# A transformer block with attention maxima run ahead: lead of eleven key tiles instead of twelve, with the split and the turn one key tile later

### What is the reference?

```python
mod = (_silu(c) @ wmod).reshape(4, 6, 1, -1)
sa, ca, ga, sb, cb, gb = (mod[:, n] for n in range(6))      # ga, gb kept at least 0.25 from 0
h = _layernorm(x) * (1 + ca) + sa
q, k, v = split(h @ Wq.T), split(h @ Wk.T + bk), split(h @ Wv.T)      # 16 heads of 8
attn = softmax(einsum('bhqd,bhkd->bhqk', q, k) / sqrt(8), axis=-1)
x = x + ga * (merge(einsum('bhqk,bhkd->bhqd', attn, v)) @ Wo.T + bo)
h = _layernorm(x) * (1 + cb) + sb
g, u = fp4_linear(h, w_gate), fp4_linear(h, w_up)
x = x + gb * fp4_linear(_silu(g) * u, w_down)
```

### What does the change do?

The lead goes from twelve key tiles to eleven. So 22 instead of 24 units run before the first scores, and the last unit of the next step is multiplied in key tile 4 of a step instead of key tile 3. The split moves from key tile 4 to 5 and the turn from 5 to 6. The K projection of chunk 2, which had the place (0, 6, 0), goes to (0, 5, 0). In step 0 of the prologue the split still follows unit 15 and the turn unit 18.

```diff
-LEAD = 12
+LEAD = 11
@@ misc(i, kt, at)
-            if kt == 5 and at == 0 and i + 1 < STEPS:
+            if kt == 6 and at == 0 and i + 1 < STEPS:
                 return ("nmT", i + 1)
             if kt == 2 and at == 0 and i > 0:
                 return ("N", i - 1)
             if c + 2 < NCH:
-                places = ((0, 4, 0), (0, 6, 0), (0, 7, 0), (1, 0, 0)) if c == 0 else ((0, 0, 1), (0, 1, 1), (0, 3, 1), (0, 7, 1))
+                places = ((0, 4, 0), (0, 5, 0), (0, 7, 0), (1, 0, 0)) if c == 0 else ((0, 0, 1), (0, 1, 1), (0, 3, 1), (0, 7, 1))
                 if here in places:
                     return (("pT", "k", "q", "v")[places.index(here)], c + 2)
@@ side(i, kt, at)
                 if at == 0 and kt == 3 and i > 0:
                     n_recip(i - 1)
-                if at == 0 and kt == 4 and i + 1 < STEPS:
+                if at == 0 and kt == 5 and i + 1 < STEPS:
                     m_split(i + 1)
```

### Where does the old version spend its time?

One profiled execution on the slowest core, in us unless ns is written; L12 is line 12 of the kernel. 1 busy time (PEld: TensorE's weight loads), 2 busy tenths in 40 slices (PEclk: granted clock), 3 DMA queues, 4 the chain that ended last, 5 costly groups with the idle time before them and its releaser, 6 DMA issues.

```text
span 902.3 us, 14117 instructions
## 1 busy us (share of the span) xinstructions
PE 831.8 (92%) x5050; PEld 336.9 (37%) x5050; DVE 755.2 (84%) x1017; ACT 658.4 (73%) x1304; POOL 361.5 (40%) x370
## 2 busy tenths in 40 slices
PE   5599899999999999999999999999999999999975
PEld 3243333333333433344333433344333433334444
DVE  6497997888898789987898789887898889895776
ACT  6016677878878788877878788777877787787841
POOL 2001153153583627634583627534581528433000
PEclk9559999999999999999999999999999999999976
DMA  3910300041113001041113001041110000000000
GB/s 112 272 34 2 118 24 13 25 130 48 36 48 106 25 2 37 13 129 48 48 49 106 13 1 37 14 129 36 48 48 13 13 19 19 13 2 1 25 1 23
DMA packets 33228, 42.53 MB, mean 47 GB/s; under 512 B 3908, under 2 KB 18696, under 8 KB 33160
## 3 DMA queue, kind: packets, MB, share of 16 engines
q1 hardware_dynamic: 33160, 41.65, 15.8%
HBM read 22.24 MB, written 18.87 MB: 46 GB/s over the span
## 4 chain that ended last, share of the span: by engine, by line
PE 72%; DVE 17%; ACT 6%; issue 3%; DMA 1%; SPq 0%; POOL 0%; DVEq 0%; POOLq 0%; ACTq 0%
PE ring L504 27%; PE o_ps L411 24%; DVE nm L1235 10%; PE ring L411 9%; PE ring L408 5%; ACT prob L911 5%; PE mx L467 4%; ACT osb L752 1%; PE mx L411 1%; DMA kparts<-prob 1%; PE ring L528 1%; DVE hsc L1335 1%; DMA kop<-kparts 0%; DVE hmax L1330 0%; DVE qop L1178 0%
## 5 line engine op out<-in xcount | busy, mean ns | idle before, releaser
L1235 DVE TENSOR_REDUCE nm<-mx 128x1 f32<-128x1024 f32 x512 | 613.3, 1215 | 113.3 <-PE mx L467 107.7
L911 ACT ACTIVATE prob<-ring 128x512 f32<-128x512 f32 x992 | 529.3, 602 | 115.8 <-PE ring L504 111.5
L467 PE MATMUL mx<-kop,qop 62*128 62x512 f32 x1024 | 397.0, 466 | 17.7 <-DMA kop<-kparts 8.7
L504 PE MATMUL ring<-qop,kop 64*128 64x512 f32 x992 | 373.3, 452 | 15.1 <-ACT prob L911 12.7
L411 PE MATMUL o_ps<-prob,vst 128*9 128x512 f32 (+1 forms) x2112 | 270.1, 583 | 12.5 <-ACT osb L752 11.2
L504 PEld LDWEIGHTS ring<-qop,kop 64*128 64x128 f32 x992 | 162.7, 185 | 278.2 <-ACT prob L911 233.6
L467 PEld LDWEIGHTS mx<-kop,qop 62*128 62x128 f32 x1024 | 170.6, 191 | 52.3 <-DVE nm L1235 36.2
L411 PEld LDWEIGHTS o_ps<-prob,vst 128*9 128x9 f32 x2112 | 32.2, 88 | 88.9 <-ACT prob L911 49.2
L1072 POOL TENSOR_TENSOR attn<-nsb,rden 128x128 f32<-128x128 f32 x31 | 12.7, 409 | 128.2 <-DVE rden L1250 128.2
L1085 POOL TENSOR_SCALAR tg<-gc 128x352 f32<-128x352 f32 x24 | 33.3, 1388 | 20.2 <-DVE gc L1343 20.2
L752 ACT ACTIVATE shift<-ring 32x128 f32<-32x128 f32 x32 | 8.6, 267 | 41.5 <-PE ring L408 41.1
(11 more groups left out here) (178 smaller groups left out, 789.5 us busy)
## 6 DMA issues: line engine op xcount, KB each, us to landing
qop<-qparts SPq DMA_DIRECT2D x64, 128.0 KB, 3.8
kop<-kparts SPq DMA_DIRECT2D x32, 256.0 KB, 3.9
kparts<-parts SPq DMA_DIRECT2D x14, 512.0 KB, 3.6
qparts<-parts SPq DMA_DIRECT2D x14, 512.0 KB, 4.7
xin<-in_L_attn_x SPq DMA_DIRECT2D x8, 256.0 KB, 3.3
qop<-shift SPq DMA_DIRECT2D x128, 4.0 KB
xres<-in_L_attn_x SPq DMA_DIRECT2D x8, 256.0 KB, 2.8
out<-res SPq DMA_DIRECT2D x7, 256.0 KB, 2.6
```

The costliest lines, as they stand in the source:

```text
L467: last = nc.tensor.matmul(mxbank(("mx", u))[:, half * 512:(half + 1) * 512], qop[rows, 2 * g + v, q * P:(q + 1) * P].bitcast(F32R), kop[ro ...
L504: nc.tensor.matmul(free(("st", i, kt, idx))[:, :], kop[at:at + SROWS, 2 * g + r // 2, kt * P:(kt + 1) * P].bitcast(F32R), qop[at:at + SROW ...
L911: nc.scalar.activation(prob[:, kt % 2, head(i, kt, idx), :], ps[:, :], ACT.Exp, scale=SCALE).then_inc(s_emp, 1)
L1235: v.tensor_reduce(nm[:, j % 2, col:col + 1], mxbank(("mx", u))[:, :], AX_X, ALU.max, negate=True).then_inc(s_mxe, 1)
```

### How long did it take before?

| | before |
|---|---|
| time, median of 3 runs | 903.71 us (903.36 to 903.93) |
| profiled execution: time, span | 904.05 us, 902.3 us |
| PE busy | 831.8 us, 92% |
| DVE busy | 755.2 us, 84% |
| ACT busy | 658.4 us, 73% |
| POOL busy | 361.5 us, 40% |
| maxima matmul, L467 | 1024 of 466 ns mean |
| scores matmul, L504 | 992 of 452 ns mean |
| maxima reduction, L1235 (DVE) | 512 of 1215 ns mean |
| mean granted clock of TensorE | 0.961; 0.50 from 40 to 70 us, 0.71 from 70 to 71 us, 1.00 behind it |

### Did it help?

The kernel now needs 0.87% more time.

The changed kernel takes 911.56 us (median of 4 runs, 909.55 to 913.63) against 903.82 us (903.36 to 903.96, 4 runs) of the kernel before beside it: 1.0087 times as long, 95% interval 1.0059 to 1.0114. The forecast was 904.6 us with a range of 902.4 to 907.2. The profiled execution of the changed kernel is its fastest, 909.55 us with a span of 907.8 us, 5.5 us above the span before.

What follows compares the result with a forecast made beforehand. The prediction took TensorE, 92% busy, to bound the steps; 903.7 - 0.6 + 1.5 + 0.3 = 904.9 us, taken down to 904.6 because part of a stall may fall in waits TensorE has anyway; range 902.4 to 907.2.

Steps and rivals of the forecast that it cites:

- the turn, the copy and the DMAs are all that may be lost: Before each next step's first scores: turn, ScalarE's copy and four small DMAs must land; losses 1.5 us plus 0.3 us.
- DVE's 84%: In the steps: DVE is 84% busy, beside TensorE, which at 92% busy bounds them.
- the slack of the shift is used up: Group 3 steps: 2.8 us of slack goes, as the shift lands at 463.1 to 463.4 plus signal, scores at 463.25.
- about ten steps tight at 0.15 us each: Of 31 steps, those without a down projection, gate and up or V projection behind the turn lose 1.5 us in all.
- 0.3 us for the first shift: At the first shift, three units instead of five stand behind its turn, which may cost 0.3 us.
- two units fewer ahead of the first scores save 0.6 us net: At the kernel's start, two maxima units fewer precede the first scores; with the cost at the end, -0.6 us.
- 1.3 us at the start: Before the first scores: 2.54 us are freed, worth about 1.3 us because scores there run at clock 0.50.
- 0.7 us at the end: At the end, one more key tile carries maxima: at most 1.9 us, mostly beside scores, so about 0.7 us lost.
- the clock may rise earlier with the earlier scores: Rival, from the start on: shift lands in time everywhere, 2.54 less 0.7 us is kept, 901.9 us; chance of faster 0.13.

### Why was the prediction wrong?

The main cause first. The change moved DVE's split of the maxima from key tile 4 to key tile 5. In the steps of group 3 that place already holds three scale instructions and a running GpSimd multiply. The split, 0.21 us in its old place, takes 0.89 us there, DVE reads no maximum for 2.2 us, and TensorE waits 0.98 us for a buffer of maxima instead of 0.17. Each of six such steps takes 24.6 us instead of 23.7: 5.3 us of the 5.5 us between the two spans. With a lead of twelve and the split and the turn late, putting the split back to key tile 4 in all groups took the time from 913.34 to 906.02 us, and putting it back in group 3 alone to 907.47 us.

- **That the turn, the copy and the DMAs are all that may be lost.** This was the step that failed. The forecast's losses were only those of the shift's landing; the split on DVE, which the diff moves as well, was in no term. DVE's 84% was named and not followed into the stage: in group 3 its list of instructions in key tile 5 would have shown the scales, and GpSimd's list a multiply about every microsecond. The trace before held the lengthening itself, in group 2, where it costs nothing: the split began at 429.35, 0.36 us behind a GpSimd multiply of 0.94 us, and took 0.60 us.
- **That the slack of the shift is used up, with about ten steps tight at 0.15 us each, and 0.3 us for the first shift.** The mechanism was right: with a lead of twelve and the turn alone late, twelve steps waited for their shift, and the kernel took 906.02 us, 2.3 us more than before, against 1.5 us forecast. The parts were sized otherwise. In the first two chunks four steps of that kernel wait 0.72 to 0.91 us (0.43 to 0.89 in the changed one); 0.5 us of such a wait is that the scores are released 4.5 us behind the turn and not 4.0. In group 3 a wait of 0.3 us costs the step at most 0.06 us, likely because TensorE had waits there anyway. The first shift was waited for by 0.61 us in the changed kernel. The Trainium skill, page "Perfetto Trace Analysis", section "DMA Instruction — HWDGE (DVE, Sync)", says that the semaphore is written by a last descriptor once the data's write is confirmed, and that the instruction's own window holds no data movement. The trace agrees in the delay: the last of the four issues in the changed kernel began at 135.52 and the scores that it released at 137.35, 1.8 us later, though an issue itself takes 0.64 us.
- **That two units fewer ahead of the first scores save 0.6 us net, 1.3 us at the start less 0.7 us at the end.** Both terms were too cautious in size: where only the lead differs, with split and turn late in both, the first copy of sums comes 2.0 us earlier and step 30 takes 0.24 us more, and the times are 911.56 us against 913.34 (the ranges overlap). But the gain hangs on what stands behind it: against the kernel before, the shift waits of the first chunks took the 2.1 us back by the sixth step. With the lead of eleven, the turn in its old place and the split half a key tile later than before, the kernel took 904.90 us against 903.72 (ratio 1.0014, interval 1.0005 to 1.0024): not a saving, and spread over 3.6 us where the kernel before spreads over 1. Its profiled run, the fastest, was 0.7 us shorter than before; of the 2.7 us gained at its start, 1.2 us went in the group-3 step of chunk 0, where the split met GpSimd multiplies and the turn waited 1.11 us for it.
- **That the clock may rise earlier with the earlier scores and make the kernel faster.** The granted clock did leave 0.50 3 us earlier, within 67 to 68 us, in the profiled run; in five profiled kernels with a lead of twelve it left it between 69 and 72 us. It did not make the kernel faster, as the rest cost more. In the changed kernel with the split of group 3 put back to key tile 4, whose first scores waited 2.18 us for their shift, it left 0.50 only at 70 to 71 us, so the gain depends on that landing.
- **The range.** 902.4 to 907.2 us held no stall bigger than a few tenths per step. The changed kernel's runs spread over 4 us. The profile of its fastest run has no stretch at the lower clock between 68 and 860 us, but a kernel with the same waits shows some: with a lead of twelve and split and turn late, the clock was 0.50 for some 3.5 us behind a 0.98 us wait and the step 1.1 us longer, twice in one execution. That such stretches and a later rise of the clock make the slower runs of the changed kernel, up to 913.63 us, is likely: the mean granted clock was 0.964 and 0.963 in its two faster runs (909.55 and 910.15 us) and 0.961 in the two slower (912.97 and 913.63). No profile of the slower runs exists, so it is not shown.

What the split met on GpSimd is named by the Trainium skill, page "SBUF — State Buffer", section "Who interferes with whom": a DVE instruction in a two-port mode and a GpSimd instruction exclude each other over one pair of ports, for the length of a whole instruction, and the one that starts first has it. The trace agrees in its times: GpSimd's multiply ran from 459.00 to 459.93 and the split, begun at 459.07, ended at 459.96. With no GpSimd instruction beside it the split took 0.16 to 0.18 us, and also in group 2 of the changed kernel, where it began 0.07 us ahead of a multiply. That the split, a `tensor_scalar` with one input, ran in a two-port mode is argued from these times and not shown.

What stays open: how much of the 0.88 us is the lengthening (0.89 less 0.17, 0.7 us) and how much the company of the scales. A split of 0.60 us in group 2 of the kernel before, with no scales beside it, left TensorE no wait for DVE in that step, which speaks for the company having a part. Moving the scales half a key tile earlier only handed the meeting on to them (0.91 us) and made the step longer, 25.07 us against 24.61 with the scales behind the split.

### What carries over to other kernels?

When a small instruction is moved in an engine's fixed order, look at what stands at its new place in each kind of step, on its own engine and on one beside which it was seen held up, not only at its own deadline: 0.2 us of work cost 0.9 us per step in one group of four and nothing that a chunk's other steps show. A transfer whose wait vanishes only just in one profile has no room for a late landing; keep the slack that hides it (here 2.8 us). And a start that comes earlier is worth only what the steps behind it don't wait back.

### What did the runs show of the hardware?

- Four DMAs of 4 KB, issued one behind the other, released their reader 4.5 us after the turn, and 1.8 us after the fourth issue began. Three times, in two kernels, it was 6.3 to 6.6 us (waits of 2.71 and 2.60 us where the same steps waited 0.71 and 0.54 in other chunks, and 2.18 us at the first scores, where two other kernels with lead eleven waited 0.61 and 0.62), without a difference in the issues.
- TensorE's granted clock fell to 0.50 (the lower level, 1.2 GHz) in the middle of a full-speed kernel, for 3 to 4 us each time: behind two waits of 0.98 us, one of 1.47 and one of 2.60, and at the end of one of 2.71 us. Not every such wait was followed by it: of the six of about 0.98 us in the execution with lead twelve and split and turn late two were, of the six in the changed kernel none.
- A split of 16 columns on DVE that began while a GpSimd instruction on 352 or 384 columns had 0.2 to 0.9 us left ended about 0.03 us behind its end, and so took 0.20 to 0.90 us; one that began 0.07 us ahead of a GpSimd multiply took its usual 0.16 us.
- A scores matmul of 64 rows and a maxima matmul of 62, on the two halves of the rows, ran beside each other: in the changed kernel one started at 462.56 and one at 462.55, and they took 0.49 and 0.50 us.
